# A bf16 gating multiply moved from GpSimd to VectorE in a mixture-of-experts layer

**Profiler page.** How to read it: one execution, slowest core, us unless ns; L and a number is a source line. 1 busy time by engine, 2 the same in 40 slices (tenths; PEclk the granted TensorE clock), 3 DMA queues, 4 the chain that set the end, 5 groups by cost and what they waited for, 6 DMA issues and landing times.

```text
span 7884.6 us, 85898 instructions; the slowest of 8 cores (7799.4 to 7884.6 us)
## 1 busy us (share of the span) xinstructions
PE 4830.9 (61%) x27904; PEld 2888.4 (37%) x27904; DVE 3429.3 (43%) x7856; ACT 3458.7 (44%) x6173; POOL 648.8 (8%) x311
## 2 busy tenths in 40 slices
PE   0003332225878887788777661877788777777662
PEld 0002222224444544455434340543454345434441
DVE  0003344443554445544555424445554554455424
ACT  0002223322555555555555433555555555555433
POOL 0000000001001110011001110110011001100110
PEclk9995555556677777777878786888788788877786
DMA  9991111212111111111111103111111111111102
GB/s 110 108 104 30 33 33 56 60 58 83 39 51 54 49 42 39 58 49 50 39 39 49 53 14 107 66 47 39 59 53 45 39 62 50 45 39 45 55 17 83
DMA packets 355247, 424.51 MB, mean 54 GB/s; under 512 B 46306, under 2 KB 325602, under 8 KB 348658
## 3 DMA queue, kind: packets, MB, share of 16 engines
q1 hardware_dynamic: 349714, 357.44, 14.3%
q0 software_dynamic: 5088, 61.58, 7.3%
HBM read 438.62 MB, written 103.00 MB: 69 GB/s over the span
## 4 chain that ended last, share of the span: by engine, by line
PE 31%; ACT 30%; DVE 15%; issue 9%; another core or an unknown queue 7%; DMA 3%; POOL 2%; DVEq 1%; ACTq 1%; SPq 0%; POOLq 0%
ACT s_sqs L989 8%; ACT s_sqs L1014 8%; ACT s_y L1046 7%; PE psA L855 5%; PE psB L855 5%; PE psB L866 5%; PE psA L866 5%; POOL s_sf L900 2%; PE p_s1C L855 2%; DMA s_x<-x2sp 2%; DVE s_c L1018 2%; DVE s_c L334 1%; PE p_gate L709 1%; DVE s_c L1036 1%
## 5 line engine op out<-in xcount | busy, mean ns | idle before, releaser
L900 POOL TENSOR_TENSOR s_sf<-s_a,s_s3b 128x1024 bf16<-128x1024 bf16 (+1 forms) x272 | 606.7, 2230 | 5044.3 <-ACT s_a L883 2592.2
L961 PE MATMUL psA<-s_we,s_sf 128*128 128x512 bf16 (+1 forms) x2048 | 718.9, 514 | 273.6 <-DVE s_w L1002 252.2
L961 PE MATMUL psB<-s_we,s_sf 128*128 128x512 bf16 (+1 forms) x2048 | 700.2, 503 | 289.6 <-DVE s_w L1002 289.6
L905 ACT ACTIVATE s_sq<-s_sf 128x1024 bf16<-128x1024 bf16 (+1 forms) x272 | 301.4, 1108 | 1225.4 <-POOL s_sf L900 1202.7
L1046 ACT ACTIVATE s_y<-s_w,s_c 128x1024 f32<-128x1024 f32 x544 | 625.9, 1151 | 354.4 <-DVE s_c L1036 350.9
L855 PE MATMUL psA<-s_xtb,s_we 128*128 128x256 bf16 x4096 | 595.5, 317 | 217.5 <-DMA s_xtb<-xtsp 169.5
L866 PE MATMUL psA<-s_xtb,s_we 128*128 128x256 bf16 x4096 | 552.5, 302 | 162.9 <-DVE s_w L1002 162.9
L883 ACT ACTIVATE s_a<-s_s1f,s_beb 128x256 bf16<-128x256 f32 x1152 | 492.4, 498 | 329.9 <-DVE s_s1f L877 329.5
L989 ACT ACTIVATE s_sqs<-s_b 128x1023 bf16<-128x1023 bf16 x544 | 576.4, 1060 | 98.9 <-DVE s_b L986 98.3
L855 PEld LDWEIGHTS psA<-s_xtb,s_we 128*128 128x128 bf16 x4096 | 454.0, 113 | 370.2 <-issue 265.1
L1014 ACT ACTIVATE s_sqs<-s_w 128x1023 bf16<-128x1023 f32 x544 | 567.5, 1043 | 0.4
(11 more groups left out here) (168 smaller groups left out, 6344.5 us busy)
## 6 DMA issues: line engine op xcount, KB each, us to landing
s_xtb<-xtsp SPq DMA_DIRECT2D x272, 512.0 KB, 4.0
s_we<-wec SPq DMA_DIRECT2D x32, 3326.8 KB, 12.5
wec<-wexp POOLq DMA_DIRECT2D x16, 3326.8 KB, 268.5
s_x<-x SPq DMA_DIRECT2D x64, 512.0 KB, 4.0
x2sp<-s_x SPq DMA_DIRECT2D x32, 512.0 KB, 2.6
s_x<-x2sp SPq DMA_DIRECT2D x32, 512.0 KB, 4.3
out<-s_x SPq DMA_DIRECT2D x32, 512.0 KB, 2.9
s_we<-wshc SPq DMA_DIRECT2D x2, 6397.8 KB, 22.6
```

Of the source, the lines that this page charges most:

```text
L900: gp.tensor_tensor(out=s_sf[:, sfo:sfo + nit * GRP], in0=s_a[:, 0:nit * GRP], in1=s_s3b[:, 0:nit * GRP], op=ALU.mult),
L905: tsq = kb.op("S", lambda s, sfo=sfo, nit=nit, pg=pg: s.activation(out=s_sq[:, pg * 2048:pg * 2048 + nit * GRP], in_=s_sf[:, sfo:sfo + nit ...
L961: wnh=wnh, pob=pob: t.matmul(pob(nh * 512, nh * 512 + wnh), s_sf[:, sfo + kt * GRP + tt * 128: sfo + kt * GRP + tt * 128 + 128], wsl[:, w2 ...
```

**Starting point.**

| What | Value |
| --- | --- |
| Time, median of 2 runs | 7958.39 us (7941.23 to 7975.55) |
| Profiled execution, its own time | 7886.15 us |
| Span of its slowest core | 7884.6 us (8 cores: 7799.4 to 7884.6) |
| TensorE busy | 4830.9 us (61%), granted clock 0.746 of full |
| VectorE busy | 3429.3 us (43%) |
| ScalarE busy | 3458.7 us (44%) |
| GpSimd busy | 648.8 us (8%), of it the multiply (L900) 606.7 us in 272 |
| Chain that ended last, by engine | TensorE 31%, ScalarE 30%, VectorE 15%, GpSimd 2% |

**Task.**

```python
def _time(space):
    return jnp.sqrt(jnp.clip(jnp.sum(space * space, -1, keepdims=True) + C, EPS))

def _lmlp(x, W1, b1, W3, b3, W2, b2):
    a = jax.nn.silu(_llinear(x, W1, b1)[..., 1:])
    s = a * _llinear(x, W3, b3)[..., 1:]          # the multiply
    h = jnp.concatenate([_time(s), s], axis=-1)
    return _llinear(h, W2, b2)

def step(y, packed):                              # one of 16 experts, all tokens
    W1, b1, W3, b3, W2, b2, wt, hit = packed
    out = _lmlp(xt, W1, b1, W3, b3, W2, b2)
    z = _lresnet(y, out, wt[:, None])
    return (jnp.where(hit[:, None], z, y), None)
```

**Patch.** The multiply of SiLU output and biased second product is issued on VectorE in place of GpSimd, with the same operands, the same shape and the same things that it waits for. It now signals on VectorE's channel. In VectorE's program it stands behind the bias adds of its group; behind it come the copy of a sum of squares out of PSUM and the next group's copy of the first product.

```diff
-            t_smul[g] = kb.op("G", lambda gp, sfo=sfo, nit=nit:
-                              gp.tensor_tensor(
+            t_smul[g] = kb.op("V", lambda v, sfo=sfo, nit=nit: v.tensor_tensor(
                 out=s_sf[:, sfo:sfo + nit * GRP],
                 in0=s_a[:, 0:nit * GRP], in1=s_s3b[:, 0:nit * GRP],
                 op=ALU.mult),
-                after=(t_silu[g], t_s3b[g]) + sf_guard, inc=chGc)
+                after=(t_silu[g], t_s3b[g]) + sf_guard, inc=chV)
```

**Predicted.** TensorE was taken to limit the routed up stage; 212 us of waited-for multiplies on GpSimd would become 74 to 132 us on VectorE, gaining 80 to 138 us. Leaning to the fast end: 7820 us, range 7765 to 7890 us.

**Effect.** New time over old: 0.9747, so faster.

The kernel got faster by 2.5%: the ratio of its time to the kernel before is 0.9747, with a 95% interval of 0.9695 to 0.9800. The median of all 12 executions after is 7839.69 us against 7923.6 us in 10 of before.

A forecast was written before the change was run, and what follows sets the result against it.

The forecast's parts named there:

- the six middle multiplies: Routed up stage: six of eight multiplies hide behind TensorE, busy 60.08 of 62.00 us, so moving them gains nothing.
- the first, the last and those of the shared expert: Multiplies on the chain: 64 × 2.27 = 145 us routed, 67 us shared, together 212 us through GpSimd.
- its lower bound: Multiply on VectorE at the bf16 copy's 0.69 us: with 0.1 us handover, 74 us on the chain.
- its upper one: Multiply on VectorE at the two-operand f32 step's 1.29 us: with 0.1 us handover, 132 us on the chain.
- Its fast end: High end of the 80 to 138 us gain on the chain, leaned to because operands are two bytes wide.
- its point of 7820 us: Whole kernel: predicted time 7820 us, 1.7% faster; chance of within 2% 0.61, of over 2% faster 0.37.
- The step that failed: TensorE: idling less, it may also keep its clock a little higher; no size given.
- the range: Whole kernel: predicted time between 7765 and 7890 us.
- The strongest other side: 256 routed groups: held-back copies add 330 us against 80 saved, about 8208 us; over 2% slower: chance 0.02.

**Why the prediction was right about the places and too small in the sum.**

A pass is one routed expert on one half of the tokens; there are 32, each with 8 groups of tokens. The main cause of the gain: a multiply that takes 693 ns on VectorE where it took 2118 ns on GpSimd (1226 ns against 4047 ns in the shared expert), at the 80 places of 272 where something waits for it, and a TensorE clock that falls less because TensorE waits less for the sum of squares behind it. On core 0 the first is 144.6 us of 197.3 us; the second is 34.0 us in the 32 matmuls behind the first sum of a pass and 7.4 us behind the last.

**Which multiplies count.** The prediction said that the six middle multiplies of each routed pass hide behind TensorE, and that only the first, the last and those of the shared expert are on the path. That was right. With only the 192 middle ones moved the kernel ran at 1.0004 of the time before; with only the 32 first ones at 0.9873, with only the 32 last and 16 shared ones at 0.9857.

**What a multiply costs on VectorE.** The prediction took the bf16 copy of the same size, 0.69 us, as its lower bound, and the two-operand f32 step, 1.29 us, as its upper one, and leaned to the lower. Measured: 0.693 us for 1024 elements, the lower bound itself, and 1.226 us for 2048, less than the doubled 1.38 us. No row of before had a multiply of two bf16 operands, so the lower bound was a lean and not a reading. Its fast end, 138 us of direct gain from the multiply's start to the square's start, stands against 136.0 us measured there (212.3 to 76.3 us on core 0); another 8.6 us came in front of the multiply, which starts sooner behind SiLU and the bias adds. But its point of 7820 us lay at that fast end of 138 us, and left nothing for the rest. The Trainium skill, page "VectorE: DVE Perf Modes", section "The perf-mode tier table (the rule you actually need)", gives `tensor_tensor` on bf16 operands in SBUF twice the rate of f32, 1224 ns for 2048 elements; the trace agrees, with 1226 ns.

**The step that failed: the clock had no term.** The prediction said that a TensorE that idles less "may also keep its clock a little higher", and gave it no price. The price was to be read from the trace of before: after the 4.13 us wait in front of the sum of squares, 32 matmuls took 5.33 us that take 3.67 us elsewhere in the same pass, at a granted clock of 0.59 and 0.74. That is 1.66 us in such a pass; over all 32 passes the row lasted 163.4 us, 51 us more than 32 times 3.50 us (both to the start of the next product). The change shortened the wait to 2.33 us in the pass shown, the clock stayed at 1.00 there, and over 32 passes the row fell from 163.4 to 129.4 us, 34.0 us. That this is the clock, and not GpSimd or VectorE, is shown by a kernel that leaves the multiply on GpSimd and only gives TensorE 24 more matmuls in the wait: the row falls to 117.2 us, and the kernel gets faster, at 0.9924 (0.9876 to 0.9973), with more work. The page "TensorE: Matmul & The Clock Gate" of the Trainium skill, section "HAM oscillation — how this bites in real kernels", describes a stage that starves TensorE again and again and so starts each of its steps at the lower clock; the trace agrees: the row of 32 matmuls takes over 5.1 us in 28 of 32 passes before and in 3 after. With 34 us on top of the fast end, 7958 − 138 − 34 = 7786 us, the prediction would have come within 0.4% of the measured 7757 us. The miss itself, 8 us below the range, is smaller than the noise of the result (7716 to 7799 us); what failed is the term.

**The clock at the second wait.** In front of the down stage TensorE waits for the last square of a pass, 5.09 us before and 3.57 us after in the passes shown, and mostly starts at the lower clock. From the last square to the first step of the down stage the whole change saved 7.4 us in 32 passes, all of it in TensorE's own work, the four matmuls of the last sum and the first ones of the down stage. The four take 0.60 us at a granted clock of 1.00 and 1.01 us at 0.50; they took over 0.9 us in all 32 passes before and in 21 after. With the last and the shared multiplies alone moved the wait was the same as after the whole change, but they took over 0.9 us in 13 passes only, and the stretch saved 16.1 us. So a shorter wait does not keep the clock each time.

**The strongest other side did not come.** The prediction named VectorE's order: a multiply that waits for SiLU could hold back the copies behind it. With the multiplies of the middle groups moved alone, where this would show most often, nothing was lost. VectorE works 27.94 of 52.94 us in an up stage after.

**What stays open.** The down stage got 9.9 us longer on core 0 (2890.5 to 2900.4 us over 32 passes), in which no instruction was changed and none of VectorE's and ScalarE's takes longer; with only a part of the multiplies moved it stayed at 2890.7 to 2891.0 us. No run looked for the reason. Why the clock fell in some passes and not in others behind waits of the same length is open too. About 18 us of core 0's 197.3 us lie in the rest of the shared expert, at the start, at the end and between the two halves of the tokens, and were not traced to a cause. The quickest executions on record lie only 170.9 us apart (7796.56 us before, 7625.69 us after), so a part of core 0's 197.3 us may belong to the profiled execution of before and not to the change.

**What to carry to other kernels.**

Count the places where an off-engine step is waited for, and not its busy time: 192 of 272 multiplies were worth nothing here, and the other 80 were worth 145 us. For each of these waits read also the first matmuls behind it: where they run longer than the same matmuls later in the stage, shortening the wait can pay a second time (34 us here), and the difference between the two rows is the most that it can give. Where the wait cannot be shortened, TensorE can be given work in it, as the faster kernel with 768 more matmuls shows.

**What the runs showed of the hardware that was not expected.**

Matmuls that only repeat a finished product made the kernel faster: 768 more of them, about 84 us of TensorE time at 0.11 us each, brought the time to 0.9924, since they stood in time in which TensorE had nothing to do, and the granted clock stood at 1.00 for the row behind in the pass shown; over 32 passes that row fell from 163.4 to 117.2 us.

A VectorE multiply of two bf16 tensors costs the same 0.69 us as a VectorE copy out of PSUM of the same size and type: 693 ns here, and 692 ns for the copy of 1024 bf16 elements per partition in the trace of before.
